# Cross attention and a routed feed-forward layer on eight cores: gates four items at a time, other engines for norms and weighing, and a new written order

## The chip, the cores and the metric

The kernel runs on the 8 cores of one Trainium2 chip. Each core has TensorE (PE, matrix products), VectorE (DVE), ScalarE (ACT), GpSimd (POOL) and SyncE (SP), which here only issues transfers. The engines run in parallel, each through its own list of instructions in order, and wait for one another with semaphores. The metric is the device time in microseconds of the slowest core. Every core does the same work on its own 8 of the 64 batch items, and no core waits for another.

## The reference

```python
x = x + xattn(layernorm(x), ctx)     # 64 items: x 128 tokens x 128, ctx 77 keys x 128; 16 heads of 8
x = x + ffn(layernorm(x))

def ffn(xf):
    g = sigmoid(xf @ gate_w.T)                          # 16 experts
    topv, topi = top_k(g, 4)
    combine[t, topi] = topv / sum(topv)
    h = silu(xf @ e_win) * (xf @ e_vin) * combine       # 16 experts of 64 hidden columns
    return h @ e_wout + (silu(xf @ ws_in) * (xf @ vs_in)) @ ws_out     # shared expert of 128
```

## The kernel before, in words

A stage of work is a function with a number, such as `score:12`. For each engine a written table (`PE_ORDER`, `ACT_ORDER`, `DVE_ORDER`, `POOL_ORDER`) lists stages in the order in which that engine issues them; `run` walks through it. Nothing is reordered later: where a stage waits, all that stands behind it on its engine waits too.

**Attention, item by item (n from 0 to 7).** `stats1`, `mean1`, `scale1` and `norm1` make the first layer norm (`xln`): statistics and the normalising on VectorE, the power -0.5 on GpSimd. `turn` transposes x and ctx on TensorE, `project` makes queries and keys, `high` (ScalarE) and `low_qk` (VectorE) split them into two parts (`qk_part`). SyncE's `spread(n)` copies these by six transfers into the layouts `kp` and `qa`; `keys` (GpSimd, item 0 on VectorE) masks them by head into `kz`. `project_v` and `values`/`tail_values` make the values. `score` (four per item), `part_max`, `turn_max`, `maxima`, `shifted`, `expo`, `attend`, `heads_out`, `turn_heads`, `one_over`, `normalise`, `turn_normal`, `heads_turned`, `project_out` and `residual1` are the softmax, its product with the values, and the output. `stats2`, `mean2`, `scale2`, `norm2` and `turn_ffn` follow.

**Gates, item by item.** `ffn_in` copies the transposed item out of PSUM; `gate`, `gate_exp` (exponential on ScalarE), `gate_den`, `gate_value`, `gate_top`, `gate_best`, `gate_rest`, `gate_keep`, `gate_comb` (VectorE, small tiles of 128x16), `turn_comb` (TensorE), `comb_turned` and `comb_low` give the transposed expert weights `combT`.

**Feed-forward, in 18 pieces (q from 0 to 17).** Nine pieces of 128 hidden columns for items 0 to 3, nine for items 4 to 7; pieces 0 and 9 are the shared expert. `hidden(q)` is six products of 128x512. `tanh(q)` and `gated(q)` form silu, `times_value(q)` multiplies by the value half. `weights(q)` spreads the expert weights over the rows; pieces 1 to 8 are multiplied by them on GpSimd (`weigh`, after ScalarE's copy `spread_weight`), pieces 10 to 17 on VectorE. `round_hidden` and `low` split the result in two parts, and `down(q)` is three products into `acc_ps`. `group_sum`, `turn_sum`, `residual2` and a store end each group of four items. Three 576 KB weights (`win_f`, `vin_f`, `wout_f`) are split into parts by `split_weights` on VectorE.

**Loads.** SyncE issues x and ctx of item 0, x and ctx of items 1 to 7, `out_w`, `win_f`, `vin_f`, then `spread(0)`, `wout_f`, `spread(1)`, the selection matrix `pick`, and the other spreads. ScalarE's queue issues `qkv` and `ident`.

`warm` is a product whose result nobody reads.

Of the kernel before, what the change touches and what calls it, by code (L numbers as in the profile page):

```python
# [77 lines left out]
warm:0 warm:0 warm:0 turn:0 warm:0 project:0 warm:0 output_bias:0 warm:0 project_v:0 warm:0 warm:0 turn:1 project:1  # L78
warm:0 warm:0 warm:0 warm:0 warm:0 warm:0 warm:0 warm:0 project_v:1 warm:0 warm:0 warm:0 score:0 warm:0 turn:2
score:1 score:2 project:2 score:3 warm:0 warm:0 warm:0 project_v:2 warm:0 turn_max:0 score:4 warm:0 score:5 warm:0  # L80
shifted:0 score:6 turn:3 shifted:1 score:7 shifted:2 project:3 warm:0 warm:0 attend:0 score:8 turn_max:1 project_v:3
score:9 turn_heads:0 shifted:3 shifted:4 score:10 turn:4 score:11 shifted:5 turn_normal:0 warm:0 project:4
project_out:0 attend:1 project_v:4 score:12 turn_max:2 score:13 turn_heads:1 turn:5 score:14 shifted:6 project:5
score:15 turn_normal:1 shifted:7 shifted:8 turn_ffn:0 project_out:1 project_v:5 gate:0 turn_max:3 attend:2 shifted:9
score:16 turn:6 shifted:10 turn_heads:2 score:17 shifted:11 turn_comb:0 score:18 project:6 score:19 turn_ffn:1
turn_normal:2 attend:3 project_v:6 score:20 project_out:2 turn_heads:3 turn:7 score:21 score:22 gate:1 turn_max:4
project:7 score:23 shifted:12 shifted:13 turn_normal:3 shifted:14 project_out:3 project_v:7 turn_max:5 score:24
attend:4 turn_comb:1 score:25 shifted:15 shifted:16 turn_heads:4 score:26 turn_ffn:2 shifted:17 score:27 gate:2
turn_normal:4 attend:5 project_out:4 turn_max:6 turn_heads:5 score:28 turn_comb:2 shifted:18 score:29 turn_normal:5
turn_ffn:3 shifted:19 project_out:5 score:30 gate:3 shifted:20 hidden:0 score:31 attend:6 turn_comb:3 turn_max:7  # L90
turn_heads:6 hidden:1 shifted:21 turn_ffn:4 turn_normal:6 project_out:6 gate:4 shifted:22 hidden:2 shifted:23
turn_comb:4 attend:7 hidden:3 turn_ffn:5 turn_heads:7 weights:1 turn_ffn:6 gate:5 turn_normal:7 weights:2 gate:6
project_out:7 hidden:4 weights:3 hidden:5 turn_comb:5 weights:4 turn_comb:6 hidden:6 weights:5 weights:6 hidden:7
down:0 weights:7 turn_ffn:7 weights:8 down:1 gate:7 hidden:8 down:2 down:3 hidden:9 hidden:10 down:4 down:5
turn_comb:7 hidden:11 weights:10 weights:11 hidden:12 down:6 hidden:13 weights:12 down:7 down:8 hidden:14 weights:13
turn_sum:8 hidden:15 weights:14 weights:15 down:9 down:10 hidden:16 hidden:17 down:11 weights:16 weights:17 down:12
down:13 down:14 down:15 down:16 down:17 turn_sum:17
# [928 lines left out]
```

## Time and profile before

| | before |
|---|---|
| median of 3 runs (lowest to highest) | 145.73 us (145.71 to 147.7) |
| profiled execution | 146.67 us |
| its slowest core (core 4), first to last instruction | 144.6 us |
| the other cores | 136.1 to 143.3 us |
| busy on core 4: PE, DVE, ACT, POOL | 115.8, 104.5, 71.2, 72.8 us |
| mean granted TensorE clock, cores 0 to 7 | 0.87 to 0.95 of full |

The profiled execution took 2.07 us more than its span, and 0.94 us more than the median. All rows below are of core 4 unless one says otherwise. A granted clock of 1.00 is 2.4 GHz, one of 0.50 is 1.2 GHz; over a stretch, the mean is shown. Busy time of TensorE counts a slow product at its slow length.

### The profile page before, as it was taken

The page shows a single profiled execution, that of the slowest core. Times are in us where ns is not written, and L with a number is a line of the kernel's source. Part 1 is how long each engine was busy: PE and PEld are TensorE (multiplying, and loading weights), DVE is VectorE, ACT ScalarE, POOL GpSimd, SP SyncE. Part 2 cuts the span into 40 slices and gives each one's busy share as a digit, 9 for nine tenths or more (in the row PEclk, how much of TensorE's full clock was granted, in tenths as well). Part 3 has the DMA queues.
Part 4 walks back from the last instruction along what each step waited for, and adds up shares of the span by engine and source line. Part 5 has one row for each costly group of instructions (what it writes and reads, how often), then busy time and mean ns, then how long its engine had stood idle before and what let it go on. Part 6 is the DMA issues. An engine that isn't in the chain of part 4 may idle for free. (4 is left out here: it accounts for less than half of the span.)

```text
span 144.6 us, 2526 instructions; the slowest of 8 cores (136.1 to 144.6 us)
## 1 busy us (share of the span) xinstructions
PE 115.8 (80%) x806; PEld 94.8 (66%) x806; DVE 104.5 (72%) x280; ACT 71.2 (49%) x200; POOL 72.8 (50%) x97
## 2 busy tenths in 40 slices
PE   4433899499889859979579998797798949999980
PEld 3323799489778648869459877564576726878850
DVE  3206657995598896597855669679989999979821
ACT  3110213166768944598336367485676625364330
POOL 7306996247363770266412201269496993734820
PEclk9999999955999985699776589999999999999999
DMA  4882266030202210202000000000000000002002
GB/s 125 208 245 111 64 167 187 25 84 2 72 18 57 70 54 5 69 18 69 23 2 0 0 0 7 0 0 0 0 0 5 2 0 0 0 0 73 0 0 73
DMA packets 10646, 6.63 MB, mean 46 GB/s; under 512 B 4042, under 2 KB 10170, under 8 KB 10634
## 3 DMA queue, kind: packets, MB, share of 16 engines
q1 hardware_dynamic: 10346, 6.14, 15.2%
q10 hardware_dynamic: 288, 0.35, 0.8%
q8 instruction: 6, 0.10, 0.3%
q14 instruction: 6, 0.05, 0.1%
HBM read 3.43 MB, written 0.52 MB: 27 GB/s over the span
## 5 line engine op out<-in xcount | busy, mean ns | idle before, releaser
L342 POOL TENSOR_TENSOR kz<-kp,ident_s 100x1024 fp32r<-100x1024 f32 (+1 forms) x14 | 19.2, 1392 | 16.6 <-DMA kp<-qk_part 16.5
L444 POOL TENSOR_TENSOR hid_lo<-hid,hid_hi 128x512 fp32r<-128x512 f32 x14 | 18.4, 1318 | 8.7 <-ACT hid_hi L552 8.6
L757 PE MATMUL acc_ps<-mx 128*128 128x128 f32 x58 | 14.1, 393 | 1.9 <-POOL mx L392 1.9
L757 PEld LDWEIGHTS acc_ps<-mx 128*128 128x128 f32 x58 | 12.1, 293 | 1.9 <-POOL mx L392 1.9
L552 ACT CAST hid_hi<-hid 128x512 fp32r<-128x512 f32 x18 | 10.9, 619 | 4.0 <-DVE hid L727 3.9
L431 POOL TENSOR_SCALAR ve<-mv 128x1 f32<-128x1 f32 x8 | 1.8, 225 | 20.8 <-DVE mv L662 20.8
L623 DVE TENSOR_REDUCE mx<-score_ps 128x4 f32<-128x312 f32 x20 | 9.4, 472 | 3.8 <-PE score_ps L804 3.8
L439 POOL TENSOR_TENSOR hid<-hid,weight 128x512 f32<-128x512 f32 x8 | 10.3, 1291 | 3.4 <-DVE hid L721 3.3
L844 PE MATMUL back<-pT,vz 128*32 128x128 f32 x256 | 11.9, 345 | 0.0
L825 PE MATMUL exp_ps<-qa,kz 100*128 100x128 f32 (+1 forms) x60 | 9.6, 289 | 1.4 <-ACT qa L495 1.2
L506 ACT ACTIVATE pT<-exp_ps 128x512 f32<-128x512 f32 (+1 forms) x15 | 9.0, 597 | 3.1 <-PE exp_ps L825 2.8
L803 PE MATMUL score_ps<-kz,qa 96*128 96x256 f32 x20 | 8.1, 407 | 2.6 <-DVE mx L623 1.6
L844 PEld LDWEIGHTS back<-pT,vz 128*32 128x32 f32 x256 | 8.8, 139 | 1.6 <-issue 0.8
L825 PEld LDWEIGHTS exp_ps<-qa,kz 100*128 100x128 f32 (+1 forms) x60 | 7.9, 194 | 2.4 <-ACT qa L495 1.6
L538 ACT ACTIVATE th<-hin_ps 128x512 f32<-128x512 f32 x11 | 6.6, 600 | 5.7 <-PE hin_ps L909 5.6
L487 ACT COPY vz<-front 64x64 f32<-64x64 f32 x16 | 3.3, 208 | 10.9 <-PE front L786 10.7
L495 ACT CAST qa<-hin_ps 4x128 fp32r<-4x128 f32 x24 | 6.1, 256 | 3.4 <-PE hin_ps L812 3.0
L666 DVE TENSOR_SCALAR xln<-x,mv,rs 128x128 f32<-128x128 f32 x8 | 6.9, 862 | 1.1 <-POOL rs L433 1.0
L721 DVE SCALAR_TENSOR_TENSOR hid<-ga,vin_ps 128x512 f32<-128x512 f32 x11 | 7.5, 682 | 0.2
L713 DVE SCALAR_TENSOR_TENSOR ga<-th,hin_ps 128x512 f32<-128x512 f32 x11 | 7.5, 680 | 0.0
L515 ACT COPY o_s<-back 128x256 f32<-128x256 f32 x8 | 3.0, 373 | 8.8 <-PE back L844 8.7
L942 PE MATMUL acc_ps<-hid_hi,wout_hi 128*128 128x512 f32 x18 | 7.2, 400 | 0.0
(161 smaller groups left out, 355.1 us busy)
## 6 DMA issues: line engine op xcount, KB each, us to landing
qa<-qk_part SPq DMA_DIRECT2D x24, 64.0 KB, 2.2
kp<-qk_part SPq DMA_DIRECT2D x24, 39.0 KB, 2.0
win_f<-in_win SPq DMA_DIRECT2D x1, 576.0 KB, 10.6
vin_f<-in_vin SPq DMA_DIRECT2D x1, 576.0 KB, 9.6
wout_f<-in_wout SPq DMA_DIRECT2D x1, 576.0 KB, 4.8
out<-win_f SPq DMA_DIRECT2D x2, 256.0 KB, 2.2
x_s<-in_x SPq DMA_DIRECT2D x1, 448.0 KB, 9.3
th<-in_pick SPq DMA_DIRECT2D x1, 320.0 KB, 3.6
```

The lines of the kernel that those rows point to most:

```text
L342: last = eng.tensor_tensor(kz[:, n % 4, :, c0:c0 + QUART * w].rearrange("p u (l k) -> p u l k", l=QUART), kp[:, n % 2, :, k0:k0 + w].bitca ...
L439: pool.tensor_tensor(hid[:, q % HBUF, :], hid[:, q % HBUF, :], weight[:, w % WBUF, :], ALU.mult).then_inc(pool_hid_ok, 1)
L444: pool.tensor_tensor(hid_lo[:, s, :], hid[:, s, :], hid_hi[:, s, :].bitcast(F32), ALU.subtract).then_inc(pool_lo_ok, 1)
L506: act.activation(pT[rows, n % 2, 4 * c:4 * c + 4, :], exp_bank(n, c)[rows, :].rearrange("p (t q) -> p t q", t=4), ACT.Exp, scale=SCALE).th ...
L552: nc.scalar.copy(hid_hi[:, s, :], hid[:, s, :]).then_inc(hid_hi_ok, 1)
L623: dve.tensor_reduce(mx[:, n, u, 0:QUART], score_bank(n, u)[:, 0:KW].rearrange("p (l k) -> p l k", l=QUART), AX.X, ALU.max).then_inc(mx_par ...
L713: dve.scalar_tensor_tensor(out=ga[:, s, :], in0=th[:, s, :], scalar=1.0, in1=hin_bank(q)[:, :], op0=ALU.add, op1=ALU.mult).then_inc(ga_ok, 1)
L721: dve.scalar_tensor_tensor(out=hid[:, q % HBUF, :], in0=ga[:, q % 2, :], scalar=0.5, in1=vin_bank(q)[:, :], op0=ALU.mult, op1=ALU.mult).th ...
L757: pe.matmul(acc_ps[:, 0:WARM], mx[:, NB - 1, :, :].rearrange("p u c -> p (u c)"), mx[:, NB - WARM // TOK:, :, :].rearrange("p n u c -> p ( ...
L803: pe.matmul(by_head[:, :, 0:MAIN], qa[0:PARTS, s, u, :], kz[0:PARTS, s, u, 0:KM], start=True, stop=True)
L825: last = pe.matmul(exp_bank(n, c)[0:w, 128 * t:128 * t + 128], kz[:, s, u, c0:c0 + w], qa[:, s, u, :], start=True, stop=True)
L844: last = pe.matmul(pv_ps[VC * g:VC * g + VC, TOK * half:TOK * half + TOK], vz[:, s4, PAIRS * tail + t, :], pT[:, s, 8 + t // 2 if tail els ...
```

## The change

- **Gates by fours.** `gate` to `comb_low`, and `ffn_in` with `ffn_in_low`, run twice, each for four items, with their small tiles in a PSUM bank instead of eight times for one.
- **ScalarE** makes both layer norms' last step (`norm1`, `norm2`, scale and bias by row, with the bias from one more small GpSimd operation per item), the high parts of the three big weights (`split_high`), and from piece 4 on the whole silu (`silu`), which does away with `tanh` and `gated` there. Its function table is then loaded at three more places.
- **VectorE** weighs pieces 1 to 8 too; ScalarE's copies `spread_weight` and GpSimd's `weigh` are gone. Three of four `low` stages move from VectorE to GpSimd.
- **Loads.** x and ctx come by items 0, 1, 2-3, 4-7; `out_w` is third on ScalarE's queue. The four large loads (`load_w`) are issued by ScalarE, number i once item i's queries have arrived.
- **Item 0.** Its keys are turned, projected and spread ahead of its queries (`first_turn_k`, `first_project_k`, `first_high_k`, `first_low_k`). ctx has 128 rows, laid out so that one transposed tile serves keys and values; keys are moved 86 wide instead of 78, and the second copy in `turned` is gone.
- **Order.** All tables are written anew; 44 `warm` instead of 29, twelve of them ahead of the first transpose.

```diff
+            act.dma_start(ident_s[:, :], ident_d).then_inc(ident_in, 16)
             act.dma_start(qkv_s[:, :], qkv_d).then_inc(qkv_in, 16)
-            act.dma_start(ident_s[:, :], ident_d).then_inc(ident_in, 16)
+            act.dma_start(out_w_s[:, :], out_w_d).then_inc(o_in, 16)
+            def load_w(i):
...
+                act.wait_ge(q_in[i % 2], 48 * (i // 2 + 1))
+                act.dma_start(dst, src).then_inc(done, 16)
...
+            def split_high(i):
...
+                act.wait_ge((win_in, vin_in, wout_in)[i], 16)
+                nc.scalar.copy(hi[:, :], f[:, :]).then_inc(split_hi, 1)
...
+            def norm2(n):
+                act.wait_ge(nm2_ok, n + 1)
+                act.activation(xln2[:, n, :], x2[:, n, :], ACT.Identity, bias=nm2[:, n, 0:1], scale=rs2[:, n, 0:1]).then_inc(xln2_ok, 1)
...
+            def silu(q):
...
+                act.activation(ga[:, q % GBUF, :], hin_bank(q)[:, :], ACT.Silu).then_inc(ga_ok, 1)
...
-            def norm2(n):
-                dve.wait_ge(rs2_ok, n + 1)
-                dve.tensor_scalar(xln2[:, n, :], x2[:, n, :], mv2[:, n, 0:1], rs2[:, n, 0:1],
-                                  ALU.subtract, ALU.mult).then_inc(xln2_ok, 1)
...
+            def gate_keep(g):
+                dve.wait_ge(rest_ok, g + 1)
+                dve.tensor_tensor(small_ps(g, 3), gval[:, of(g), 0:EXPERTS], grest[:, of(g), 0:EXPERTS], ALU.subtract).then_inc(keep_ok, 1)
...
+            def gate(g):
+                pe.wait_ge(f_hi_ok, g + 1)
+                for b in range(GROUP):
+                    last = pe.matmul(small_ps(g, 0)[:, b, :], f_f[:, GROUP * g + b, :], gateT_s, start=True, stop=True)
+                last.then_inc(gate_mm, 1)
```

The start of VectorE's list, up to item 0's second parts (`qk_part`) and values. Before:

```order
L606 TENSOR_SCALAR xln<-x_s,mv,rs 128x128
L598 BN_STATS st<-x_s 128x6 x2
L602 BN_AGGR mv<-st 128x2
L598 BN_STATS st<-x_s 128x6
L578 COPY bv_rep<-out_w_s 128x128
L602 BN_AGGR mv<-st 128x2 x2
L598 BN_STATS st<-x_s 128x6
L614 SCALAR_TENSOR_TENSOR qk_part<-front,qkv_s,qk_part 128x78
L614 SCALAR_TENSOR_TENSOR qk_part<-front,qkv_s,qk_part 128x128
```

Now:

```order
L625 BN_STATS st<-x_s 128x6
L629 BN_AGGR mv<-st 128x2
L614 SCALAR_TENSOR_TENSOR qk_part<-exp_ps,qkv_s,qk_part 128x86
L625 BN_STATS st<-x_s 128x6 x2
L629 BN_AGGR mv<-st 128x2 x2
L603 COPY bv_rep<-out_w_s 128x128
L634 SCALAR_TENSOR_TENSOR qk_part<-front,qkv_s,qk_part 128x128
```

The keys' low part stands ahead of everything that needs items 2 and later or `out_w`; the queries' low part stands behind `bv_rep`, as before.

ScalarE's list in the second group of the feed-forward stage, around the last gate (`gexp`) and the last expert weights (`combT`). Before:

```order
L545 COPY weight<-comb_ps 128x512
L538 ACTIVATE th<-front 128x512
L523 COPY f_f<-score_ps 128x128
L524 CAST f_hi<-score_ps 128x128
L528 ACTIVATE gexp<-score_ps 128x16
L545 COPY weight<-exp_ps 128x512
```

Now (line 552 is the exponential of the four gates, 556 `combT`, 571 silu):

```order
L571 ACTIVATE ga<-front 128x512
L552 ACT_TABLE_LOAD
L552 ACTIVATE score_ps<-score_ps 128x64
L583 COPY vin_f<-acc_ps 128x512
L556 CAST combT<-score_ps 80x512
L571 ACT_TABLE_LOAD
L571 ACTIVATE ga<-hin_ps 128x512
```

Two table loads stand around the one exponential of items 4 to 7, where before the last item's exponential stood between other work without one.

TensorE's list where the second group's expert weights are transposed. Before, the last item's, ahead of hidden:11:

```order
L942 MATMUL acc_ps<-hid_hi,wout_hi 128x512
L943 MATMUL acc_ps<-hid_lo,wout_hi 128x512
L944 MATMUL acc_ps<-hid_hi,wout_lo 128x512
L883 MATMUL score_ps<-ident_s,comb 80x128
L907 MATMUL front<-f_hi,win_hi 128x512
```

Now, all four items' together, ahead of hidden:12:

```order
L975 MATMUL acc_ps<-hid_hi,wout_hi 128x512
L976 MATMUL acc_ps<-hid_lo,wout_hi 128x512
L977 MATMUL acc_ps<-hid_hi,wout_lo 128x512
L917 MATMUL score_ps<-ident_s,comb 80x128 x4
L942 MATMUL hin_ps<-f_hi,win_hi 128x512
```

The transposes stand behind five `down` stages (4 to 8), which follow the four products of `gate:1`; the whole gate chain of group 1 has to fit beside them.

## Rows read from the trace of the kernel before

**Rows 1.** Busy time by stage: start, attention, feed-forward, end; PEclk is the granted clock.

```profile
0.00:22.75 22.75, 13.36 (x57) 12.02 (x57) 9.44 (x36) 4.17 (x13) 12.76 (x32) 1.00 0.56 158
22.75:96.90 74.15, 63.47 (x587) 53.93 (x587) 55.71 (x166) 44.35 (x142) 30.78 (x41) 0.84 0.12 34
96.90:139.97 43.07, 38.30 (x163) 28.43 (x161) 38.69 (x78) 22.15 (x46) 29.27 (x26) 1.00 0.02 7
139.97:144.60 4.63, 0.65 (x4) 0.42 (x4) 0.69 (x1) 0.59 (x1) 0.00 (x0) 1.00 0.19 57
```

**Rows 2.** Timeline, start of the kernel: start us, us, engine, what, idle before.

```profile
8.01 0.59 ACT L473 ACTIVATE qk_part<-front,qkv_s 128x78 fp32r<-128x78 f32 x2 [1.23 <-PE front L778]
13.00 0.23 DVE L578 COPY bv_rep<-out_w_s 128x128 f32<-128x128 f32 x1 [1.26 <-DMA out_w_s<-in_out_w]
13.48 0.54 DVE L614 SCALAR_TENSOR_TENSOR qk_part<-front,qkv_s,qk_part 128x78 fp32r<-128x78 f32 x2
14.04 1.97 SPq L367 DMA_DIRECT2D kp<-qk_part  x3
17.68 3.70 PE L757 MATMUL acc_ps<-mx 128*128 128x128 f32 x16
19.11 1.49 DVE L342 TENSOR_TENSOR kz<-kp,ident_s 100x1024 fp32r<-100x1024 f32 x2
22.75 0.36 PE L803 MATMUL score_ps<-kz,qa 96*128 96x256 f32 x1
24.85 0.91 PE L757 MATMUL acc_ps<-mx 128*128 128x128 f32 x6
```

**Rows 3.** Transfer issues: KB each and us to landing; then two issues on SyncE's queue.

```profile
qa<-qk_part SPq DMA_DIRECT2D x24, 64.0 KB, 2.2
3.70 2.42 SPq L374 DMA_DIRECT2D win_f<-in_win  x1
6.16 1.13 SPq L375 DMA_DIRECT2D vin_f<-in_vin  x1
```

**Rows 4.** Timeline around 51 us: VectorE's second norms, then TensorE's wait.

```profile
45.76 0.47 DVE L666 TENSOR_SCALAR xln<-x,mv,rs 128x128 f32<-128x128 f32 x1 [0.22 <-POOL rs L433]
51.03 2.00 DVE L666 TENSOR_SCALAR xln<-x,mv,rs 128x128 f32<-128x128 f32 x1
54.09 0.44 PE L883 MATMUL acc_ps<-ident_s,comb 128*80 128x128 f32 x1 [1.71 <-DVE comb L701]
```

**Rows 5.** Granted clock (last but two) behind that wait, core 4.

```profile
55.00:60.00 5.00, 5.00 (x47) 4.19 (x47) 2.41 (x7) 2.30 (x9) 0.00 (x0) 0.50 0.11 27
```

**Rows 6.** Groups of ScalarE: busy us, mean ns.

```profile
L473 ACT ACTIVATE qk_part<-front,qkv_s 128x128 fp32r<-128x128 f32 x8 | 2.9, 363 | 0.0
L511 ACT CAST pick<-th 80x1024 fp32r<-80x1024 f32 x1 | 1.0, 1037 | 0.0
L460 ACT ACT_TABLE_LOAD x1 | 1.3, 1283 | 1.7 <-PEq L1016 1.7
L552 ACT CAST hid_hi<-hid 128x512 fp32r<-128x512 f32 x18 | 10.9, 619 | 4.0 <-DVE hid L727 3.9
```

**Rows 7.** Groups of VectorE and GpSimd that go or move.

```profile
L666 DVE TENSOR_SCALAR xln<-x,mv,rs 128x128 f32<-128x128 f32 x8 | 6.9, 862 | 1.1 <-POOL rs L433 1.0
L674 DVE TENSOR_SCALAR gden<-gexp 128x16 f32<-128x16 f32 x8 | 4.9, 614 | 0.7 <-ACT gexp L528 0.5
L713 DVE SCALAR_TENSOR_TENSOR ga<-th,hin_ps 128x512 f32<-128x512 f32 x11 | 7.5, 680 | 0.0
L439 POOL TENSOR_TENSOR hid<-hid,weight 128x512 f32<-128x512 f32 x8 | 10.3, 1291 | 3.4 <-DVE hid L721 3.3
```

**Rows 8.** The chain that ended last: one piece's products, and the very end.

```profile
121.21 0.23 PE hin_ps L907
139.70 0.25 PE acc_ps L944
141.30 0.69 DVE win_f L737
```

More of the change, by code:

```diff
@@ L77 @@
 PE_ORDER = """
[L78 to L97, printed above, removed]
+warm:0 warm:0 warm:0 warm:0 warm:0 warm:0 warm:0 warm:0 warm:0 warm:0 warm:0 warm:0 first_turn_k:0 warm:0 warm:0
@@ new lines @@
+turn_max:5 attend:4 turn_ffn:2 score:25 shifted:15 shifted:16 turn_heads:4 score:26 shifted:17 turn_ffn:3 score:27
+turn_normal:4 attend:5 turn_max:6 project_out:4 turn_heads:5 score:28 shifted:18 turn_normal:5 score:29 gate:0
+score:30 project_out:5 shifted:19 score:31 hidden:0 turn_max:7 shifted:20 hidden:1 shifted:21 attend:6 shifted:22
+hidden:2 shifted:23 turn_heads:6 turn_ffn:4 turn_comb:0 turn_normal:6 attend:7 project_out:6 weights:1 hidden:3
+turn_ffn:5 turn_heads:7 weights:2 down:0 hidden:4 turn_normal:7 weights:3 turn_ffn:6 down:1 project_out:7 weights:4
@@ L98 @@
+weights:5 down:2 hidden:5 hidden:6 hidden:7 turn_ffn:7 weights:6 weights:7 hidden:8 weights:8 down:3 hidden:9
+hidden:10 hidden:11 gate:1 down:4 down:5 down:6 down:7 down:8 turn_comb:1 hidden:12 turn_sum:8 weights:10 weights:11
+hidden:13 hidden:14 weights:12 weights:13 hidden:15 weights:14 hidden:16 weights:15 weights:16 down:9 down:10
+hidden:17 down:11 weights:17 down:12 down:13 down:14 down:15 down:16 down:17 turn_sum:17
 """
 ACT_ORDER = """
-turned:0 high:0 values:0 turned:1 high:1 values:1 turned:2 high:2 maxima:0 values:2 expo:0 turned:3 expo:1 expo:2
@@ L111 @@
[L111 to L113 removed]
+first_turned_k:0 norm1:0 first_high_k:0 turned:0 high:0 norm1:1 norm1:2 values:0 norm1:3 turned:1 high:1 load_w:0
+values:1 turned:2 high:2 maxima:0 values:2 norm1:4 turned:3 expo:0 high:3 expo:1 expo:2 values:3 norm1:5 norm1:6
@@ new lines @@
+heads_out:0 turned:4 norm1:7 split_high:0 high:4 maxima:1 values:4 heads_turned:0 expo:3 turned:5 expo:4 expo:5
+high:5 load_w:1 load_w:2 heads_out:1 maxima:2 values:5 load_w:3 heads_turned:1 expo:6 turned:6 expo:7 expo:8
+maxima:3 high:6 heads_out:2 expo:9 expo:10 expo:11 values:6 heads_turned:2 norm2:0 norm2:1 heads_out:3 turned:7
+maxima:4 high:7 heads_turned:3 expo:12 expo:13 expo:14 norm2:2 maxima:5 norm2:3 heads_out:4 expo:15 expo:16 expo:17
+split_high:1 heads_turned:4 heads_out:5 maxima:6 ffn_in:0 round_pick:0 heads_turned:5 expo:18 gate_exp:0 values:7
@@ L149 @@
+low:16
 """
@@ L327, in build @@
         POOL_LOW = [q for q in range(PIECES) if q not in DVE_LOW]
-        POOL_WEIGH = [q for q in range(PIECES) if q not in DVE_WEIGH and routed(q) is not None]
         def wait_weighed(eng, q):
@@ L557, in group_sum @@
                 nc.scalar.copy(acc_s[:, g % 2, :], acc_ps[:, :]).then_inc(acc_ok, 1)
-            run(ACT_ORDER, (round_pick, turned, high, values, maxima, expo, heads_out, heads_turned, ffn_in, gate_exp, comb_turned,
-                            tanh, spread_weight, round_hidden, group_sum))
+            run(ACT_ORDER, (first_turned_k, first_high_k, load_w, round_pick, split_high, turned, high, values, maxima, expo, heads_out, heads_turned,
+                            ffn_in, gate_exp, comb_turned, tanh, silu, round_hidden, group_sum, norm1, norm2))
         @block.vector
```

450 lines of the change are left out of this document (230 added, 220 removed).

## The prediction

> **What bounds the kernel now.** I read busy time by stage first, and cut it where one kind of work hands over to the next: the first `score`, the last `project_out`, the last `down`. [rows 1] gives 22.75, 74.15, 43.07 and 4.63 us. The reader should look at two columns, TensorE's busy time and its granted clock, since a slow TensorE counts as busy.
>
> The start, 22.75 us, is waiting. Item 0's first parts are ready at 8.60 us on ScalarE, but VectorE makes the second ones only at 13.48, because `bias_rows` stands ahead of them and `out_w` arrives at 13.0 [rows 2]. Everything behind follows from that: spreading from 14.04, masking from 19.11, first score at 22.75. Also TensorE is at 1.2 GHz there: 16 instructions of `warm` take 3.70 us, or 0.46 for each `warm` of two, whereas right after the first score six take 0.91, or 0.30 each [rows 2]. (The view's clock column says 1.00 for that stretch; the durations show the lower level.)
>
> In the attention stage TensorE is busy 63.47 of 74.15 us, idle 10.7, at a mean clock of 0.84 [rows 1]. A share s at half rate gives 1 - s/2 = 0.84, s = 0.32: 23.7 us at half rate, in which 11.9 us of progress are lost. So its work at full rate is 63.5 - 11.9 = 51.6 us, 70% of the stage. What makes it wait is mostly VectorE's small chain. The clearest place is at 51 us: `norm2`, which took 0.47 us five us before, takes 2.00, the expert weights are late, TensorE waits 1.71 us [rows 4], and then the clock is 0.50 [rows 5]. VectorE's mean for `norm2` is 862 ns, and 614 ns for a `gate_den` of 16 columns [rows 7].
>
> In the feed-forward stage TensorE is busy 38.30 of 43.07 us at full clock, and the chain that ended last is its products, 0.23 to 0.25 us each [rows 1, 8]. The end, 4.63 us, is the copy, transposes, addition and store [rows 1, 8].
>
> **The start.** Now the keys of item 0 wait for neither layer norm nor `out_w`, x and ctx of item 1 are asked for ahead of the rest, and 1.2 MB of weights are no longer in front of the spreads. But twelve `warm` come first. From 1.9 us they take 12 x 0.46 = 5.5 us [rows 2], so the keys' transpose begins at 7.4. Then, each step from a row: copy, three `warm`, projection, high and low part, to about 9.2 if TensorE has reached full rate by then, to 10.4 if not. Three issues of spreading take 1.97 us, a copy lands 2.2 us after its issue [rows 2, 3], masking 1.49. Queries follow some 2 to 3 us later: 11.3 or 13.6, plus 1.3 for the later issues, plus 2.2, is 14.8 or 17.1. Ahead of the first score in TensorE's list stand item 1's projection and eight `warm`, which brings it to 15.6 or 19.5. I take 17.0, nearer the full rate, since TensorE has little pause from 1.9 us on. Term: 17.0 - 22.75 = -5.75 (from -3 to -7).
>
> **Attention stage: what TensorE must do.** Its end now has one more `hidden` (six products), three more minus one `weights`, and two `down` ahead of it: 6 x 0.235 + 0.235 + 6 x 0.235 = 3.05 us; gates and transposes moved behind it give back about 0.9. Work at full rate: 51.6 + 3.05 - 0.9 = 53.7.
>
> **What VectorE must do.** It loses seven `norm2` (7 x 0.86 = 6.0 us), about 2.5 of `norm1`, two thirds of the small gate work (a set of nine operations costs about 2.7 us per item, some five sets lie in this stage, and one set for four items costs about 3.5: 10), and 2.3 of weight splitting. It gains three `weigh` at 0.68 each, 2.1, taking the cost of `gated`, the nearest one [rows 7]. 55.7 - 20.8 + 2.1 = 37 us: no longer a bound. The gate chain of items 0 to 3 has `hidden:0` to `hidden:2` to hide it, 3 x 1.4 = 4.2 us of TensorE plus an attention's parts. If that cover is gone, it costs up to the 4 to 5 us of the chain, once instead of eight times.
>
> **What ScalarE must do.** It had 44.35 us [rows 1]. It gains: eleven norms at about 0.363 [rows 6], 4.0; three casts of 1152 columns, from 1.037 us for 1024 [rows 6] about 1.2 each, 3.6; four large issues, from 2.42 and 1.13 for the first two on SyncE [rows 3] and at most the latter for the others, 4.7; rounding, one silu and its table load, 1.283 [rows 6], 3.1. It gives back the smaller half of `turned`, four of every five gate copies and two weight copies, 7.0. 44.35 + 15.4 - 7.0 = 52.8 us, 80% of the stage that I forecast. That is the tightest engine beside TensorE, and `load_w:0` makes it wait until item 0's queries are there; queued behind are item 1's values and item 2's turning. By the times above that wait is 0 to 2 us, beside a TensorE that waits for the same queries.
>
> The Trainium skill (ScalarE: Activation LUTs, What ACT_TABLE_LOAD costs) says each operand that is one value per row adds about 93 ns to an activation. The norms have two, the row I used has one; by the page they would be an estimated 1.0 us more in all, and no run here shows a norm on ScalarE yet.
>
> **What remains of waits.** The wait at `turn_comb` occurs twice instead of eight times, so idle time falls from 10.7 to perhaps 6, and with fewer pauses of 1.5 us and more the half-rate loss from 11.9 to perhaps 6: 53.7 + 6 + 6 = 65.7, say 66. These two halvings are the least certain of my numbers; between nearly none left (57) and all left (74). Term: 66 - 74.15 = -8.15.
>
> **Feed-forward stage.** TensorE's 38.3 us lose the 3.05 moved ahead: 35.3. For a piece, TensorE needs 10 x 0.235 = 2.35 us; VectorE 2 x 0.68 = 1.37; ScalarE 0.6 + 0.62; GpSimd one operation of 1.3 instead of two [rows 6, 7, 8]. So TensorE stays the bound, with more room than before. What is late next is the gate chain of items 4 to 7. It starts when `gate:1` ends: table load 1.28, exponential 0.2, VectorE 3.3 to 4.3, hops between engines 0.3, together 5 to 6 us. Beside it lie five `down`, 15 x 0.235 = 3.5. A wait of 1.5 to 2.5 us is left. Copying and splitting 512 columns at once ahead of `hidden:9` (0.6 + 0.6 + 1.3 with hops, against 2.8 of TensorE work, and `low` stages before it on GpSimd) may leave 1.5. With 1.3 of other idle time I get 5.3: 35.3 + 5.3 = 40.6. Term: -2.5 (from -4 to +1, the latter if the cover of either chain fails). VectorE's backlog of weighing costs nothing while 17 us of products remain behind `turn_comb:1` against 12 us of VectorE work. The end keeps its operations: 0.
>
> **The sum.** 17.0 + 66 + 40.6 + 4.6 = 128.2 us of span, plus 2.07 around it 130.3 against 146.67 profiled, and as the median before is 0.94 under that execution, 129.3. **Forecast 129 us.**
>
> **Rivals.** *Table loads that cost more than their row.* The load must also wait until ScalarE is empty. If that doubles 1.28, both loads around the last exponential count and the group 1 chain is 2 x 1.28 = 2.6 longer, uncovered: 132. For it: three loads on the busiest stretch, two in one chain. Against: before shows a single load, at the start, with nothing to drain. The Trainium skill (same page and section) gives 1.38 us of drain beside a load of 1.283; the load's length agrees with the row, the drain no run here shows, and with it the estimate would be 2.8 later than the forecast.
>
> *ScalarE becomes the bound.* Its 52.8 us come in a fixed order with waits between; before, it was busy 60% of the stage and idle 40%. If it cannot exceed 71%, the stage is 74 us long again: 137. At 66% it is 80, and the total 143, no change by the bound below.
>
> *Fewer pauses than I allow.* If nothing but TensorE's own work counts, the stage takes 57 to 60: 120 to 123. For it: VectorE's load falls by a third; against: items still pass the chain through four engines.
>
> *Slower than before: half rate throughout.* A pause drops the clock, and it stays low though TensorE is then fully busy [rows 4, 5]. The gate groups and `load_w:0` are new pauses, and more of the stage now hangs on TensorE, so each us at half rate costs half a us, where before it was partly idle. The forecast has 12 us at half rate. It needs 17 us more loss, so 46 us at half rate of a stage then 83 long; at 60 us at half rate the total is 152. Against: before, 24 us.
>
> *The start gains nothing* (twelve `warm` at half rate, then late queries): 135.
>
> **How the numbers follow.** Forecast, 123 to 135: 0.60. Costlier tables: 0.08. ScalarE the bound: 0.12, a third of it at no change. Fewer pauses: 0.12. No gain at the start: 0.03. Half rate: 0.05. A measurement of this kernel can tell about 2% (2.9 us) from no change. Faster by more: 0.60 + 0.08 + 0.08 + 0.12 + 0.02 = 0.90; within: 0.05; slower: 0.05. The bounds of the terms together reach from 15.6 + 57 + 39 + 4.6 = 116 to 20 + 74 + 44 + 4.6 = 143 of span; leaving out the corners and half rate, the range is 119 to 140.
>
> **What would show it.** The first score near 17 us; the last `project_out` near 83; TensorE's clock in between above 0.9; VectorE near 37 us and ScalarE near 53 of that stage; table loads of 1.28 us; a wait of about 2 us at the group 1 `turn_comb`; the last product near 123.6. I am wrong if ScalarE is above 85% busy with TensorE waiting for `maxima` or `expo`, or if low clock covers more than a third of the stage.

## The result: 129.4 us, and the profile after

| | before | after |
|---|---|---|
| median (lowest to highest, 4 runs each) | 146.03 us (145.71 to 147.7) | 129.37 us (128.61 to 130.66) |
| profiled execution | 146.67 us | 128.61 us |
| its slowest core, first to last instruction | 144.6 us (core 4) | 126.65 us (core 5) |
| the other cores | 136.1 to 143.3 us | 122.7 to 126.6 us |
| busy: PE, DVE, ACT, POOL | 115.8, 104.5, 71.2, 72.8 us | 109.7, 73.0, 78.2, 65.7 us |

The ratio of after to before is 0.871, with a 95% interval from 0.836 to 0.906: 13% faster. In some executions one die runs at a lower clock; ratios with an interval, here and below, leave those out, and a dash stands where too few others are left. The rows of this section are of core 5 of the changed kernel. First busy time by stage, cut at the same events as [rows 1]; the columns are stretch, length, busy us of PE, PEld, DVE, ACT and POOL, granted clock, DMA share, GB/s.

```profile
0.00:15.91 15.91, 13.20 (x86) 12.62 (x87) 7.63 (x27) 5.67 (x14) 10.32 (x26) 1.00 0.47 118
15.91:87.13 71.22, 61.25 (x593) 51.32 (x593) 42.52 (x124) 50.96 (x133) 35.31 (x49) 0.88 0.27 63
87.13:121.85 34.72, 34.62 (x156) 27.31 (x155) 22.14 (x52) 21.00 (x35) 20.09 (x18) 1.00 0.03 9
121.85:126.65 4.80, 0.66 (x4) 0.42 (x4) 0.69 (x1) 0.59 (x1) 0.00 (x0) 1.00 0.18 55
```

| stage | before | forecast | after |
|---|---|---|---|
| start | 22.75 | 17.0 | 15.91 |
| attention | 74.15 | 66 | 71.22 |
| feed-forward | 43.07 | 40.6 | 34.72 |
| end | 4.63 | 4.6 | 4.80 |

Of the 17.95 us that the span lost, 6.84 come from the start, 8.35 from the feed-forward stage, and only 2.93 from attention. The time was forecast within half a per cent, but two stages missed by 5 to 6 us in opposite directions.

**The start.** The timeline (start, length, engine, line, operation) answers to [rows 2]:

```profile
1.89 5.49 PE L784 MATMUL acc_ps<-mx 128*128 128x128 f32 x24 [1.89 <-POOL mx L391]
7.17 0.42 PE L799 MATMUL exp_ps<-ident_s,ctx_s 128*128 128x128 f32 x1
8.36 0.87 PE L784 MATMUL acc_ps<-mx 128*128 128x128 f32 x6
9.35 1.92 SPq L370 DMA_DIRECT2D kp<-qk_part  x3
12.87 1.81 DVE L344 TENSOR_TENSOR kz<-kp,ident_s 100x1024 fp32r<-100x1024 f32 x2 [0.16 <-DMA kp<-qk_part]
15.91 0.36 PE L836 MATMUL score_ps<-kz,qa 96*128 96x256 f32 x1
```

Six products of `warm` take 0.87 us at 8.36, against 24 in 5.49 at 1.89 (6 in 1.37): TensorE is at full rate before the projections. Spreading starts at 9.35 instead of 14.04 and VectorE masks at 12.87 instead of 19.11.

**The attention stage** has one long pause, which nothing before had in this form. The same view around it:

```profile
30.19 3.17 SPq L370 DMA_DIRECT2D kp<-qk_part  x3
32.27 0.33 ACTq L460 DMA_DIRECT2D vin_f<-in_vin  x1
32.64 0.71 ACTq L460 DMA_DIRECT2D wout_f<-in_wout  x1
35.15 0.34 ACTq L460 DMA_DIRECT2D th<-in_pick  x1
41.62 2.41 POOL L344 TENSOR_TENSOR kz<-kp,ident_s 100x1024 fp32r<-100x1024 f32 x2 [8.80 <-DMA kp<-qk_part]
44.09 0.58 PE L836 MATMUL score_ps<-kz,qa 96*128 96x256 f32 x1 [6.37 <-POOL kz L344]
```

Within 2.9 us ScalarE issues `vin_f`, `wout_f` and `pick`, 1.47 MB together. GpSimd waits 8.80 us for a spread key copy, and TensorE 6.37 us for GpSimd. The landing times of all 24 key copies, least, median and most, show how late one was:

```profile
DMA to landing us min/median/max: 2.0/2.3/10.1
```

The late one is the last of item 4's three key copies. It was issued at 31.41, 0.86 us ahead of the first of the three large loads, and landed at 41.56. Item 4's last query copy, issued at 34.91, landed only at 43.59, so the masking is not the only thing late. The other seven cores of this execution pause at the same place, for 2.9 to 6.5 us; on five of them (0 to 3 and 7) the keys were masked in time, and TensorE starts about 0.1 us after the last query copy has landed. The transfers that stop TensorE are thus item 4's key or query copies, whichever lands last.

Busy time during the pause, right behind it, and in a later stretch that no long pause precedes:

```profile
37.70:44.09 6.39, 0.02 (x2) 0.00 (x1) 0.29 (x1) 0.65 (x2) 2.41 (x2) 0.55 0.90 180
44.09:50.00 5.91, 5.91 (x60) 5.38 (x61) 2.09 (x7) 3.45 (x10) 4.52 (x8) 0.62 0.05 12
66.00:75.00 9.00, 9.00 (x66) 7.64 (x66) 5.95 (x26) 6.57 (x17) 1.84 (x5) 0.64 0.00 0
```

In the pause the DMA engines are 90% busy and move 180 GB/s, while TensorE and VectorE stand and GpSimd, once the copy is there, masks for 2.41 us. Behind it the clock is 0.62, though TensorE is fully busy.

**The feed-forward stage** has no such place. TensorE is busy 34.62 of 34.72 us. The gate chain of items 4 to 7, for which I had allowed a wait:

```profile
99.47 0.96 PE L911 MATMUL score_ps<-out_w_s,f_f 128*128 128x16 f32 x8
99.58 1.28 ACT L552 ACT_TABLE_LOAD   x1
100.88 0.21 ACT L552 ACTIVATE score_ps<-score_ps 128x64 f32<-128x64 f32 x1
101.12 0.23 DVE L692 TENSOR_SCALAR score_ps<-score_ps 128x64 f32<-128x64 f32 x1 [3.20 <-ACT score_ps L552]
103.63 0.40 PE L977 MATMUL acc_ps<-hid_hi,wout_lo 128*128 128x512 f32 x1
103.77 0.29 DVE L723 TENSOR_TENSOR comb<-score_ps,rsum 128x128 f32<-128x128 f32 x1
104.11 0.64 PE L917 MATMUL score_ps<-ident_s,comb 128*80 128x128 f32 x4
```

The table load starts beside the gate's own products, not behind them. VectorE is done at 104.06, TensorE's fifth `down` at 104.03, and the transposes start at 104.11: no wait.

Three groups of ScalarE (busy us, mean ns, idle before) answer to [rows 6] and [rows 7]:

```profile
L508 ACT ACTIVATE xln<-x_s,nm,rs 128x128 f32<-128x128 f32 x8 | 3.8, 492 | 0.7 <-POOL nm L429 0.6
L512 ACT ACTIVATE xln<-x,nm,rs 128x128 f32<-128x128 f32 x8 | 3.8, 492 | 0.8 <-POOL nm L437 0.8
L571 ACT ACT_TABLE_LOAD x2 | 2.6, 1283 | 0.0
```

### The profile page after: what moved, and what is told of

Its sections match the earlier page's. It is cut to its first block, busy times and chain, and to the rows that moved or that the text cites. A ratio compares the mean times of both kernels' runs of the same rounds, so it can differ in the third digit from the quotient of the medians.

```text
span 126.7 us, 2477 instructions; the slowest of 8 cores (122.7 to 126.7 us)
## 1 busy us (share of the span) xinstructions
PE 109.7 (87%) x836; PEld 91.7 (72%) x836; DVE 73.0 (58%) x203; ACT 78.2 (62%) x183; POOL 65.7 (52%) x93
## 2 busy tenths in 40 slices
DMA packets 11116, 6.95 MB, mean 55 GB/s; under 512 B 4112, under 2 KB 10640, under 8 KB 11104
## 3 DMA queue, kind: packets, MB, share of 16 engines
q10 hardware_dynamic: 960, 2.58, 8.9%
## 4 chain that ended last, share of the span: by engine, by line
PE 58%; POOL 13%; issue 13%; ACT 7%; DVE 6%; DVEq 0%; POOLq 0%
POOL kz L344 8%; PE acc_ps L784 6%; PE back L877 6%; PE exp_ps L858 4%; PE score_ps L836 3%; PE hin_ps L942 2%; PE acc_ps L977 2%; PE acc_ps L976 2%; PE acc_ps L975 2%; PE hin_ps L944 2%; PE hin_ps L943 2%; PE vin_ps L944 2%; PE vin_ps L942 2%; PE vin_ps L943 2%; PE comb_ps L858 2%
## 5 line engine op out<-in xcount | busy, mean ns | idle before, releaser
L442 POOL TENSOR_TENSOR hid_lo<-hid,hid_hi 128x512 fp32r<-128x512 f32 x17 | 21.7, 1296 | 20.6 <-ACT hid_hi L578 20.6
L643 DVE TENSOR_REDUCE mx<-score_ps 128x4 f32<-128x312 f32 x20 | 9.5, 474 | 11.4 <-PE score_ps L837 11.3
L836 PEld LDWEIGHTS score_ps<-kz,qa 96*128 96x128 f32 x20 | 4.2, 210 | 9.5 <-POOL kz L344 7.4
L877 PE MATMUL back<-pT,vz 128*32 128x128 f32 x256 | 9.5, 293 | 0.3
L748 DVE TENSOR_TENSOR hid<-ga,back 128x512 f32<-128x512 f32 x7 | 4.8, 685 | 5.1 <-ACT ga L571 2.5
L634 DVE SCALAR_TENSOR_TENSOR qk_part<-front,qkv_s,qk_part 128x128 fp32r<-128x128 f32 (+1 forms) x15 | 4.3, 324 | 5.4 <-ACT qk_part L483 5.4
L753 DVE TENSOR_TENSOR hid<-hid,comb_ps 128x512 f32<-128x512 f32 x10 | 6.8, 681 | 0.8 <-PE comb_ps L959 0.7
L976 PE MATMUL acc_ps<-hid_lo,wout_hi 128*128 128x512 f32 x18 | 7.1, 395 | 0.0
L977 PE MATMUL acc_ps<-hid_hi,wout_lo 128*128 128x512 f32 x18 | 7.1, 395 | 0.0
L643 DVE TENSOR_REDUCE mx<-vin_ps 128x4 f32<-128x312 f32 x12 | 5.7, 474 | 1.0 <-PE vin_ps L837 1.0
L483 ACT ACTIVATE qk_part<-front,qkv_s 128x128 fp32r<-128x128 f32 (+1 forms) x15 | 4.5, 349 | 2.5 <-PE front L811 2.5
```

The lines of the kernel that those rows point to most:

```text
L442: pool.tensor_tensor(hid_lo[:, s, :], hid[:, s, :], hid_hi[:, s, :].bitcast(F32), ALU.subtract).then_inc(pool_lo_ok, 1)
L643: dve.tensor_reduce(mx[:, n, u, 0:QUART], score_bank(n, u)[:, 0:KW].rearrange("p (l k) -> p l k", l=QUART), AX.X, ALU.max).then_inc(mx_par ...
L836: pe.matmul(by_head[:, :, 0:MAIN], qa[0:PARTS, s, u, :], kz[0:PARTS, s, u, 0:KM], start=True, stop=True)
L877: last = pe.matmul(pv_ps[VC * g:VC * g + VC, TOK * half:TOK * half + TOK], vz[:, s4, PAIRS * tail + t, :], pT[:, s, 8 + t // 2 if tail els ...
L976: pe.matmul(acc_ps[:, :], wout_hi[:, w], hid_lo[:, s, :], start=False, stop=False, skip_group_check=True)
L977: pe.matmul(acc_ps[:, :], wout_lo[:, w], hid_hi[:, s, :], start=False, stop=(p == HT - 1), skip_group_check=True).then_inc(wout_mm, 1)
```

## The experiments

Every run was timed against the kernel before on its own chip. One letter a: the changed kernel; e: it with an edit; b: the kernel before with an edit.

| run | median us | kernel before on that chip | ratio (95%) |
|---|---|---|---|
| a0_same_chip | 128.23 (126.9 to 130.79) | 144.96 | - |
| e1_spaced | 125.15 (122.21 to 126.62) | 144.96 | - |
| e2_small_rows | 125.45 (124.16 to 126.44) | 144.96 | - |
| e3_sp_queue | 123.02 (120.67 to 125.28) | 144.96 | 0.837 (0.827 to 0.848) |
| e4_tanh | 132.4 (131.74 to 132.82) | 145.93 | - |
| e5_norm2_dve | 129.73 (129.32 to 130.44) | 145.93 | 0.888 (0.880 to 0.897) |
| b1_loads | 147.89 (146.93 to 148.95) | 145.93 | 1.011 (0.997 to 1.026) |
| b2_weigh | 145.9 (144.17 to 147.07) | 145.93 | 0.998 (0.991 to 1.006) |
| b3_loads_split | 146.53 (145.6 to 147.23) | 145.53 | 1.016 (1.007 to 1.025) |
| e3_again | 124.5 (123.17 to 125.55) | 145.53 | 0.860 (0.845 to 0.875) |
| e6_no_warm | 125.16 (124.81 to 126.72) | 145.53 | 0.867 (0.861 to 0.873) |
| e7_six_warm | 122.7 (121.66 to 123.73) | 145.53 | 0.848 (0.839 to 0.858) |

### Do the large loads make the pause?

**a0_same_chip**: the changed kernel, unedited.

> The changed kernel again, on the chip of the next three, so that they have it beside them. Expected 128 to 130 us, with TensorE's pause of 3 to 6.5 us ahead of the second score of item 4 on every core.

It took 128.23 us on this chip, the reference point for the next three. On its slowest core (core 1) the keys are masked in time, and TensorE waits for the last query copy of item 4, which lands 8.6 us after its issue, at 42.63; it starts at 42.72. The view finds no engine to name and says "issue" (in all, times, longest):

```profile
PE score_ps L836 <- issue: 5.7, 1, 5.7
```

Its cores show what the pause costs. The six that pause, by 3.4 to 6.9 us, take 123.3 to 127.2 us; core 3, which waits 1.4 us there, and core 7, which does not wait, take 117.4 and 117.8.

This run and the next four in one table: longest landing of a key and of a query copy on the slowest core, and TensorE's longest single wait for either, over all eight cores.

| run | key copy, us | query copy, us | longest wait, us |
|---|---|---|---|
| a0_same_chip | 7.3 | 8.6 | 6.9 |
| e1_spaced | 6.9 | 3.9 | 3.2 |
| e2_small_rows | 5.9 | 6.2 | none |
| e3_sp_queue | 4.5 | 3.3 | 0.8 |
| e3_again | 4.9 | 3.6 | 1.5 |

**e1_spaced**: the second, third and fourth load are issued one item apart, behind `high` of items 5, 6 and 7, still by ScalarE.

```diff
-high:5 load_w:1 load_w:2 heads_out:1 maxima:2 values:5 load_w:3 heads_turned:1
+high:5 load_w:1 heads_out:1 maxima:2 values:5 heads_turned:1
...
+high:6 load_w:2 heads_out:2
...
+high:7 load_w:3 heads_turned:3
```

> The loads of wout and pick are issued one item later each (behind high:6 and high:7 instead of right behind vin's). Theory 1, the late large loads hold up the spread of item 4's keys (10.1 us from issue to landing instead of 2.3): with one large load in flight instead of three the landing takes 4 to 7 us, the pause falls from 6.4 to 0 to 3 us, and the total by 2 to 6 us, to 123 to 127, a later spread may be late instead. Rival, the pause is the order of GpSimd or VectorE and not the transfer: the pause and the total stay.

It is 3.1 us below a0. The issues are at 31.95, 42.04 and 50.17 us, so mostly one load is on its way at a time. TensorE's waits for keys on its slowest core (in all, times, longest) are three shorter ones:

```profile
PE score_ps L837 <- POOL kz L345: 5.3, 3, 3.2
```

The longest ends a chain that starts with a key copy issued at 30.91, 1.0 us ahead of `vin_f`: one large load is enough to hold up a copy issued just before it, by 6.95 us to landing.

**e2_small_rows**: the same bytes, issued at the same places on the same queue, but most of them in rows of 512 B.

```diff
-                act.dma_start(dst, src).then_inc(done, 16)
+                if i == 1 or i == 2:
+                    act.dma_start(pd[:, :, 0, :], ps[:, :, 0, :]).then_inc(done, 16)
+                    act.dma_start(pd[:, :, 1, :], ps[:, :, 1, :]).then_inc(done, 16)
+                    act.dma_start(dst[:, 1024:], src[:, 1024:]).then_inc(done, 16)
```

> vin and wout are loaded at the same places, in three transfers each, the first two in rows of 512 bytes instead of 4608. Theory 1a, each small packet of a spread waits behind one large packet of the other queue: the landing of item 4's keys falls to 3 to 5 us, the pause to 0 to 2 us, total 123 to 126. Theory 1b, the spreads share bandwidth by bytes whatever the packets: the landing stays at 8 us or more and so does the total, 128 to 131. Four more issues on ScalarE's queue cost up to 2 us in either case.

It is 2.8 us below a0. No wait of TensorE for spread keys or queries is left on any core, but there is a new one of up to 2.1 us for ScalarE, whose list the added issues hold up. So with all loads still at one place of the list, shorter rows take the pause away. The rows are not quite alone: the loads are also cut in three, and their issues stretch over 5.2 us (32.17 to 37.33) instead of 2.6. The packets of ScalarE's queue rise from 960 to 3072 for the same 2.58 MB. The result agrees with the Trainium skill (DMA: Bandwidth & Descriptors, Queues, rings and completion order), by which a DMA engine takes its queues in turn, a packet at a time. From that it would follow that a queue of small packets waits longer where its neighbour's packets are long. How long one packet took no run here shows.

**e3_sp_queue** and **e3_again**: the loads go to the spreads' own queue, each behind a finished set of spreads.

```diff
-spread_q:3 spread_k:4 spread_q:4 spread_k:5 spread_q:5 spread_k:6 spread_q:6
+spread_q:3 spread_k:4 spread_q:4 load_w:1 spread_k:5 spread_q:5 load_w:2 spread_k:6 spread_q:6 load_w:3
```

> The three late loads are issued by SyncE, behind the spreads of items 4, 5 and 6, so that they share one queue with the spreads and stand in line. Theory 1: item 4's keys are no longer behind a large load, they land in 2 to 3 us and the pause is gone; items 5, 6 and 7 wait for a load of about 3 us each in front, which those items have time for. Total 122 to 126. Rival: a queue in line holds item 5's keys longer than two queues side by side, the pause comes back one item later, total 128 to 131.

> e3 once more, unchanged, on the same chip as the two variants of it, so that these can be compared with it: 121 to 125 us, ratio 0.83 to 0.85 to the kernel before, and no wait over 1.5 us of TensorE for the keys in the attention stage. If the pause for the keys comes back, the placing on the queue was not what removed it.

The first gives 123.02, the second 124.5 us on another chip, where the kernel before also took 0.6 more. Of TensorE's waits for keys, 0.5 us are left on the slowest core of the first and 2.0 us, in two, on that of the second. e3_sp_queue's page has the granted clock in 40 slices, and its attention stage is 63.5 us:

```profile
PEclk9999999999999999999855999999999999999996
```

```profile
15.82:79.35 63.53, 59.28 (x593) 49.48 (x592) 41.78 (x124) 50.73 (x133) 34.22 (x49) 0.95 0.27 71
```

The changed kernel's row, below, has seven low slices in two stretches, where e3's has three in one, beside the last slice of the span:

```profile
PEclk9999999999995558999985599999999999999999
```

Three edits that share nothing but the large loads (when, in what rows, on which queue) each shorten the pause by half or more and take away 3 to 5 us; no run of the three (at most 126.62) is as slow as the fastest of a0 (126.9). That the large loads make the pause is shown. Spacing and queue are not told apart in e3, which changes both (issues at 33.73, 38.24 and 44.82); its median is 2 us below that of e1, spaced wider, but their ranges overlap.

### The tables, the norms, the weighing

**e4_tanh**: silu by `tanh` and `gated` in all 18 pieces, hence no later table loads.

```diff
-TANH = 4
+TANH = 18
...
-silu:4 ... silu:17                      # ScalarE
+tanh:4 ... tanh:17
...
+gated:4 ... gated:17                    # VectorE, each ahead of times_value
```

> The changed kernel with tanh and gated for all 18 pieces instead of silu from piece 4 on: no table load in the feed-forward stage, fourteen more VectorE operations of 0.68 us. If the switches cost ScalarE 2.66 us each and lie on the path (the rival of the costlier tables), the total falls by 2 to 5 us. If they cost their 1.28 and lie beside TensorE's products, nothing is gained, and VectorE goes from 22 to about 31 us of a stage of 35: total the same within 1.5 us, or up to 3 us slower.

132.4 us, with one table load instead of four: slower than the changed kernel by 3 to 4 us. Its feed-forward stage, and what ScalarE waits for (in all, times, longest):

```profile
84.70:124.75 40.05, 37.38 (x156) 26.19 (x154) 31.21 (x66) 18.24 (x34) 20.22 (x18) 1.00 0.03 8
```

```profile
ACT hid_hi L581 <- DVE hid L756: 11.6, 11, 2.2
```

The stage is 5.3 us longer and VectorE has 9.1 us more in it. Rounding waits for VectorE's products. So the three later table loads cost less than the fourteen `gated` that they do away with, and taking this one part back costs five of the 8.35 us that the stage gained.

**e5_norm2_dve**: `norm2` as `tensor_scalar` on VectorE again, at eight places of its list.

```diff
-                act.activation(xln2[:, n, :], x2[:, n, :], ACT.Identity, bias=nm2[:, n, 0:1], scale=rs2[:, n, 0:1]).then_inc(xln2_ok, 1)
+                dve.tensor_scalar(xln2[:, n, :], x2[:, n, :], mv2[:, n, 0:1], rs2[:, n, 0:1],
+                                  ALU.subtract, ALU.mult).then_inc(xln2_ok, 1)
```

> The changed kernel with the second layer norm's last step back on VectorE, eight operations. Theory: GpSimd's masking holds VectorE's norms up (2.00 instead of 0.47 us in the kernel before), but with gates by fours nobody waits for one norm, so it costs 0 to 2 us. Rival: the move to ScalarE is what brought the attention stage down; then the total rises by 3 to 6 us.

129.73 us against 128.23 to 129.37 of the changed kernel: a difference of 0.4 to 1.5 us, which these runs don't tell from none. The rival, 3 to 6 us slower, did not come. VectorE pays more for each than ScalarE does:

```profile
L685 DVE TENSOR_SCALAR xln<-x,mv,rs 128x128 f32<-128x128 f32 x8 | 5.7, 714 | 0.0
```

**b2_weigh**: in the kernel before, pieces 1 to 8 weighed on VectorE, without ScalarE's copies.

```diff
-DVE_WEIGH = (10, 11, 12, 13, 14, 15, 16, 17)
+DVE_WEIGH = (1, 2, 3, 4, 5, 6, 7, 8, 10, 11, 12, 13, 14, 15, 16, 17)
...
```

> The kernel before with all weighing on VectorE: ScalarE's eight copies and GpSimd's eight products are gone, VectorE has eight products more. Theory: in the first half of the feed-forward stage GpSimd's two operations of 1.3 us for a piece set the pace, and the stage falls from 43 to 39 or 40 us: total 141 to 144. Rival: VectorE, with the gates of items 5 to 7 item by item, is the bound there; the total stays or rises by up to 3 us.

No difference, ratio 0.998. GpSimd is rid of 12 us and ScalarE of 4, but both had room. VectorE is busy 35.8 of 42.8 us of the feed-forward stage here, so I take it to bound that stage together with TensorE. Alone the move brings nothing; whether it pays beside the silu or the gates by fours was not run.

### The start

**b1_loads**: in the kernel before, the early loads as in the changed one, and no large load ahead of the first spreads.

```diff
-            sp.dma_start(out_w_s[:, :], out_w_d).then_inc(o_in, 16)
+            for j, (a, b) in enumerate(LOADS[1:]):
+                sp.dma_start(x_s[:, a:b, :], x_d[a:b].rearrange("b t d -> t b d")).then_inc(x_in[j + 1], 16)
...
-            sp.dma_start(win_f[:, :], win_d).then_inc(win_in, 16)
...
                 if n == 0:
+                    sp.dma_start(win_f[:, :], win_d).then_inc(win_in, 16)
```

> The kernel before with the early loads of the changed one alone: x and ctx by items 0, 1, 2-3, 4-7, out_w third on ScalarE's queue, win and vin behind item 0's spread. Theory: the start is what its loads make it, VectorE's low part of item 0 comes at 9 to 10 us instead of 13.5 and the first score at 17 to 20 instead of 22.75; the total falls by 2 to 5 us, unless the large loads then hold up item 1's spread, in which case by nothing.

147.89 us, not faster; the first score comes at 24.19. VectorE's second parts of item 0 come at 9.06 instead of 13.48, but then VectorE stands at the split of a weight that has not come, ahead of item 0's keys:

```profile
21.12 0.76 DVE L587 CAST win_hi<-win_f 128x1152 fp32r<-128x1152 f32 x1 [8.38 <-DMA win_f<-in_win]
22.41 1.49 DVE L343 TENSOR_TENSOR kz<-kp,ident_s 100x1024 fp32r<-100x1024 f32 x2
```

**b3_loads_split**: b1, and that split moved behind `part_max:2`.

```diff
-norm1:3 stats1:7 split_weights:0 mean1:5 low_qk:1 mean1:6 keys:0
+norm1:3 stats1:7 mean1:5 low_qk:1 mean1:6 keys:0
...
+part_max:2 split_weights:0
```

> The kernel before with the early loads of b1, and in addition the high part of the first large weight (split_weights:0 on VectorE) moved from ahead of item 1's low part and item 0's keys to behind part_max:2. Theory (at the start, what VectorE's list has ahead of the keys decides, the loads are only the other half): the 8.4 us that VectorE stood for win in b1 are gone from in front of the keys, the first score comes at 16 to 18 us instead of 24.2 in b1 and 22.75 in the kernel before, and with an attention and feed-forward stage that stay as they are the time is 139 to 142 us, ratio 0.955 to 0.975. Rival (the wait only moves behind the first scores, since win lands at 21 us anyway and split_weights:0 now stands ahead of later part_max stages): first score earlier, but the time stays within 1.5% of the kernel before, 144 to 147.

The first score now comes at 15.82 us, as early as in the changed kernel, 6.9 earlier than before. The time is still 146.53 us, if anything 1.6% above the kernel before:

```profile
15.37 2.07 SPq L369 DMA_DIRECT2D kp<-qk_part  x3
15.82 0.39 PE L806 MATMUL score_ps<-kz,qa 96*128 96x256 f32 x1
27.48 0.58 PE L806 MATMUL score_ps<-kz,qa 96*128 96x256 f32 x1 [6.71 <-POOL kz L344]
```

```profile
15.82:95.80 79.98, 64.07 (x585) 54.50 (x586) 55.51 (x170) 44.51 (x142) 32.17 (x44) 0.81 0.21 54
```

The attention stage is 80.0 us instead of 74.2, so of 6.9 us 5.8 are given back. The first give-back is plain: three large loads are issued from 13.80 us on, item 1's keys at 15.37, a key copy takes up to 8.2 us, and TensorE stands 6.71 us for them. It is the pause of the changed kernel again, at another place and with all transfers on one queue. So one queue for both is not in itself the cure; what counts is how much is on its way around the issue of an awaited copy. My expectation of 139 to 142 us was wrong, its rival right.

### The warm products

Both edits are made to e3 and compared with e3_again.

**e6_no_warm**: without the ten `warm` stages behind the first score.

```diff
-project_v:1 score:0 score:1 warm:0 turn:2 score:2 score:3 project:2 warm:0 turn_max:0 warm:0 warm:0 warm:0 warm:0
+project_v:1 score:0 score:1 turn:2 score:2 score:3 project:2 turn_max:0
...
-shifted:2 warm:0 warm:0 warm:0 warm:0 project_v:3
+shifted:2 project_v:3
```

> The version with the large loads on the spreads' own queue (e3), with the ten warm stages behind the first score left out (20 products of 128x128, 0.275 us each in its rows, issued about every 0.13 us, some 2.5 us in all). Theory (they only fill time in which TensorE waits for the softmax of the first items): no change, within 1 us of e3. Rival 1 (they lie on TensorE's path in a stage where TensorE is the bound): up to 2.5 us faster, 120.5. Rival 2 (without them TensorE pauses and the granted clock falls to half in the following stretch): 2 to 5 us slower than e3, with PEclk below 9 between 16 and 35 us.

0.7 us more by the medians, and intervals that touch. The clock between 23 and 46 us differs much more than the time. First e6_no_warm, then e3_again:

```profile
23.00:46.00 23.00, 21.93 (x191) 19.57 (x190) 11.99 (x34) 15.08 (x45) 11.29 (x17) 0.61 0.40 92
```

```profile
23.00:46.00 23.00, 21.61 (x264) 18.47 (x262) 16.29 (x48) 19.74 (x61) 14.71 (x19) 1.00 0.46 117
```

TensorE is equally busy but gets through 191 products instead of 264; only the tail of the left-out products lies in this stretch. By the last `project_out` these two cores are level to half a us (83.4 against 82.85), since e3_again's slowest core has its own slow stretch later.

The slowest core hides most of the effect. The median of the eight cores' spans is 122.1 to 122.4 us in the four runs of e6, and 118.4 to 119.0 in the four of e3_again. So the products that nobody reads keep the clock up at this place and save a typical core some 3.8 us. The metric shows 0.7 of it, because in every run of e3_again one or two cores are slow all the same. The second rival of the expectation came true on most cores.

**e7_six_warm**: six `warm` instead of twelve ahead of the first transpose.

```diff
-warm:0 warm:0 warm:0 warm:0 warm:0 warm:0 warm:0 warm:0 warm:0 warm:0 warm:0 warm:0 first_turn_k:0
+warm:0 warm:0 warm:0 warm:0 warm:0 warm:0 first_turn_k:0
```

> e3 with six warm stages instead of twelve ahead of the first transpose. Theory (the twelve hold the key's transpose back by 2.7 us and item 0's keys lie on the path to the first score): transpose at 4.5 instead of 7.2 us; but ident and ctx must be there, and TensorE is then not yet at full rate, so projection and spreading follow at the slow length: first score 14 to 15 us instead of 15.8, time 1 to 2 us below e3. Rival (the rate counts for more: the pause before the transpose keeps TensorE at half rate until after the first scores): first score 16 us or later, time equal to e3 or up to 2 us above.

The start follows the first expectation; the key's transpose is at 4.61 instead of 7.17 us, and TensorE is at full rate by 6.49 (six products in 0.90 us, against 1.49 at 4.85):

```profile
4.61 0.45 PE L807 MATMUL exp_ps<-ident_s,ctx_s 128*128 128x128 f32 x1
4.85 1.49 PE L792 MATMUL acc_ps<-mx 128*128 128x128 f32 x6
6.49 0.90 PE L792 MATMUL acc_ps<-mx 128*128 128x128 f32 x6
14.08 0.36 PE L844 MATMUL score_ps<-kz,qa 96*128 96x256 f32 x1
```

122.7 against 124.5 us; the intervals overlap, so 1.8 us is likely rather than proven; the median of the eight cores' spans gains only some 0.3 us (118.2 against 118.5, medians of four runs). Against the kernel before it is 0.848 (0.839 to 0.858). This and e3 are the fastest versions that were run.

## Why the prediction was right in its time and wrong in two terms

**Right: what bounds the start.** The term was -5.75 us, measured -6.84. The steps that the trace shows came close: transpose 7.4 forecast, 7.17 measured; second parts 9.2, measured 9.02; one copy 2.2. b1 and b3 show that it needs both halves, the loads and what VectorE's list has ahead of the keys.

**Wrong: what remains of waits, in the attention stage.** The step was "idle time falls from 10.7 to perhaps 6". It fell to 71.22 - 61.25 = 10.0 us, and 6.37 of that is one pause that the prediction does not name. The gates' own waits went as I said. I priced the large loads as issue time on ScalarE, up to 4.7 us (by the rows named, four issues even come to 2.42 + 3 x 1.13 = 5.8; they took 0.3 to 0.7 each), and as a wait of `load_w:0`, and never asked what 1.47 MB in flight do to the small copies issued just before and beside them. The rows for it were there in part: the median query copy landed in 2.2 us [rows 3]. The pause costs by its length and by the clock behind it (0.62): in a0 the cores with it are 5.5 us and more behind the two that hardly pause. A shorter slow stretch stands at this place even without it (three slices on a0's core 7). With it removed, e3's stage is 63.5 to 67.5 us, around the 66 of the forecast.

**Nearly right: what each engine must do.** The full-rate work of TensorE was put at 53.7. The stage's clock of 0.88 means 2 x 0.12 x 71.2 = 17.1 us at half rate, of which 2 x 0.45 x 6.39 = 5.8 lie in the pause; the other 11.3 lose 5.6 us. So the work is 61.25 - 5.6 = 55.6, 2 more. The prediction took no share of the slow time out for pauses; reckoned in its way the work is 61.25 - 8.5 = 52.7, 1 less. The half-rate loss of 6 was about right by the first way, 2.5 too small by the second. ScalarE has 50.96 us (forecast 52.8), VectorE 42.5 (forecast 37; what the 5.5 us consist of I did not take apart). Neither came near the stage's length.

**Wrong: the feed-forward stage's waits.** The step was "a wait of 1.5 to 2.5 us is left", and 5.3 us of idle in all; measured 0.1. The chain was counted from the end of `gate:1` at 5 to 6 us against 3.5 of cover. It is 104.11 - 100.3 = 3.8 us against 3.75, because the table load runs beside the gate's products (99.58 to 100.86) and VectorE needs 2.9 instead of 3.3 to 4.3. The transposed weights of `hidden:9` and 1.3 us of "other idle time" did not show either: TensorE's 34.6 us are the 35.3 forecast.

The two misses, +5.2 and -5.9 us, cancelled. That the sum was 128.2 against 126.65 is therefore largely luck.

**The rivals.** *Costlier tables* is refuted for these places: the load starts 0.02 us after the operation ahead of it and the next one begins 0.01 to 0.02 us after it ends, at all three later loads, and without them the kernel is slower (e4). They are not free, though: the first of them, at 84.54, stands right ahead of a copy for which TensorE waits 0.85 us, and in e4 that wait is gone. The Trainium skill (ScalarE: Activation LUTs, What ACT_TABLE_LOAD costs) has 1.28 us for the load, which the trace bears out (1283 ns), and a drain of 1.38 us beside it, which it does not. Its rule on pointer operands is near: by it a norm of 128 columns takes an estimated 0.48 us, the row shows 0.492, where I had taken 0.363. *ScalarE the bound* did not happen: 51 of 71 us, and the longest wait of TensorE for it in the stage is that one of 0.85 us. *Fewer pauses*, 120 to 123 us, did not happen, but e3 comes near its time once the loads are out of the way (medians 123.0 and 124.5, fastest run 120.67); its attention stage is 63.5 us and not 57 to 60, and the feed-forward stage makes up for it. *Half rate throughout* did not happen; its mechanism did, in two stretches of some 6 and 9 us.

**Open:** why the clock is low from 66 to 75 us, with no pause over 0.8 us between 44 and 75, and why the cores of one execution of the same program differ so (e3_again: 116.3 us at a mean clock of 0.980, 122.4 at 0.944). What gates by fours bring alone was not tried: it takes a different order on four engines. The same holds for `split_high` on ScalarE.

## What to carry to other kernels

A large load that nobody waits for yet can still stop the kernel: price it by the awaited small transfers that are issued while it is in flight or just ahead of it, and start one at a time; the best that was tried put each on the copies' own queue, behind a finished set of them (e3). Where the metric is the slowest of eight cores, look at the other seven too: they show what an edit does when the slowest hides it (e6). A gain at the start counts only once the next item's inputs come earlier too (b3 gave back 5.8 of 6.9 us). When a total comes out right, compare the stages before trusting the reasons.
